# Attention and expert layer: projections in four parts, pieces of the tail placed anew over the steps

### What is the reference?

```python
q, k, v = x @ Wq, x @ Wk, x @ Wv                 # two halves of 32 per head, rope on q and k
a1, a2 = softmax(q1 k1^T * s + mask), softmax(q2 k2^T * s + mask)
out = (a1 - lam * a2) @ v
out = group_norm(out)                            # over time and the 64 channels of a head
x = layernorm(x + (out * gn_w + gn_b) * (1 - LAMBDA_INIT) @ Wo)
w, e = top2(softmax(x @ gate_w.T))
x = layernorm(x + sum_k w_k * ((silu(x @ w_gate[e_k]) * (x @ w_up[e_k])) @ w_down[e_k]))
```

### What does the change do?

The twelve projections of a batch get a step for each of their four parts (before: two halves in neighbouring steps). The rotation (VectorE, and its GpSimd part) stands in the step of the last part (before: one step after the first half), and the copy to the rounded part goes from VectorE to ScalarE, two steps later. The next input is rounded in four pieces of a chunk, one a step from step 27 (before: whole, at steps 31 and 32), and each part waits for its chunk. The eight norm passes stand one a step from step 12 (before: two), and each quarter of the first output projection waits for its own two passes (before: for all eight). Residual add and its statistics stand in neighbouring steps, routing in four steps instead of two, the chunk statistics singly.

```diff
-STARTS = {0: 0, 4: 1, 8: 2, 12: 3, 16: 4, 24: 5, 27: 6, 33: 7, 36: 8, 39: 9, 42: 10, 44: 11}
+FILL_STEPS = [
+    (1, 1, 2, 2),
+    (4, 4, 4, 5),
+    (7, 8, 9, 10),
+    (12, 12, 13, 13),
+    (15, 16, 16, 16),
+    (18, 19, 19, 21),
+    (24, 24, 24, 24),
+    (29, 30, 32, 32),
+    (34, 34, 34, 35),
+    (37, 37, 38, 38),
+    (40, 40, 42, 42),
+    (44, 44, 45, 45),
+]
...
-X_ROUND, X_LOW = 31, 32
-TAIL_PE = {9: [("gn", 0)]}
-OP0 = 16
+X_ROUND = 27
+OPROJ = [14, 17, 18, 20, 21, 22, 23, 25, 26, 27, 28, 29, 30, 31, 32, 33]
+CHUNK_STEPS = [18, 40, 37, 39, 48, 48, 54, 55]
+NORM0 = 12
+DONE = OPROJ[-1]
+TAIL_PE = {9: [("gn", 0)], DONE + 12: [("rank", 0)]}
+for _n, _s in enumerate(OPROJ):
+    TAIL_PE[_s] = [("oproj", _n // 4, _n % 4)]
 for _i in range(NT):
-    for _q in range(4):
-        TAIL_PE[OP0 + 4 * _i + _q] = [("oproj", _i, _q)]
-for _i in range(NT):
-    TAIL_PE[OP0 + 19 + _i] = [("xT", _i)]
...
+    TAIL_PE[DONE + 4 + _i] = [("xT", _i)]
+for _i in range(2):
+    TAIL_PE[DONE + 8 + _i] = [("logits", 0, _i)]
...
 # GpSimd
-                    for idx in fills(s, last, 1):
+                    for idx in fills(s, last, 2):
+                        if SEQ[idx][0] != "v":
+                            low_part(group_no(b, idx), half(b, idx))
+                    for idx in fills(s, last, 0):
                         if SEQ[idx][0] != "v":
                             rope(group_no(b, idx), fill_no(b, idx), SEQ[idx][0])
-                    for idx in fills(s, last, 3):
...
 # TensorE
                 elif kind == "oproj":
                     i, q = task[1], task[2]
+                    if i == 0:
+                        pe.wait_ge(norm_ready, b * FC + 2 * q + 2)
                     if q == 0:
-                        pe.wait_ge(norm_ready, b + 1)
                         tail_bank_free(pe, b, "oproj", i)
...
+            def project(b, first, idx, c):
+                if idx == THIS_BATCH:
+                    pe.wait_ge(xl_ready, (b + 1) * DC + c + 1)
+                if c == 0 and SEQ[idx][0] != "v" and not (first and idx < 2):
+                    pe.wait_ge(w_in[idx % 2], 16 * (b * (NGRP // 2) + idx // 2))
+                fill_part(*SEQ[idx], c, wqk[idx % 2][:], fill_no(b, idx))
...
-                    for idx in fills(s, last, 1):
-                        fill_part(*SEQ[idx], 1, wqk[idx % 2][:], fill_no(b, idx))
+                    for idx, c in parts_of(s, last, False):
+                        project(b, first, idx, c)
                     if not first:
                         for task in TAIL_PE.get(s, []):
                             tail_task(b - 1, 1 - par, task)
-                    for idx in fills(s, last, 0):
...
+                    for idx, c in parts_of(s, last, True):
+                        project(b, first, idx, c)
...
 # ScalarE
-            def round_x(b, src):
-
-                act.wait_ge(xT_in, 16 * (b + 1))
-                nc.scalar.activation(xh[:], src, ACT.Copy).then_inc(xh_ready, 1)
+            def round_x(b, c, src):
+
+                if c == 0:
+                    act.wait_ge(xT_in, 16 * (b + 1))
+                nc.scalar.activation(xh[:, c, :], src, ACT.Copy).then_inc(xh_ready, 1)
+
+            def high_part(n, r2, total):
+
+                at_least(act, stacked[r2], total)
+                apart(act)
+                act.wait_ge(rope_done, n + 1)
+                nc.scalar.activation(parts[r2][:, 0, :], turned[:], ACT.Copy).then_inc(hi_done, 1)
+
+            mine = {10: [("gn", 0)], DONE + 1: [("ln", 0)], DONE + 11: [("wt", 0)]}
             for c in range(FC):
-                mine.setdefault(12 + c // 2, []).append(("norm", c))
...
+                mine.setdefault(NORM0 + c, []).append(("norm", c))
...
-                    if s == X_ROUND and not last:
-                        round_x(b + 1, xl[:].bitcast(F32))
-                    for idx in fills(s, last, 1):
+                    if X_ROUND <= s < X_ROUND + DC and not last:
+                        round_x(b + 1, s - X_ROUND, xl[:, s - X_ROUND, :].bitcast(F32))
+                    for idx in fills(s, last, 2):
+                        if SEQ[idx][0] != "v":
+                            high_part(group_no(b, idx), half(b, idx), stack_total(b, idx) - GROUP_COUNT)
+                    for idx in fills(s, last, 0):
                         if SEQ[idx][0] == "v":
                             take_v(SEQ[idx][1], fill_no(b, idx), (b + 1) * KV)
...
 # VectorE
-            mine = {7: [("gstats", 0)], 10: [("gvar", 0)], 11: [("gaffine", 0)]}
+            mine = {8: [("gstats", 0)], 10: [("gvar", 0)], 11: [("gaffine", 0)], DONE + 2: [("ln", 0)],
+                    DONE + 10: [("route", 0)], DONE + 11: [("picks", 0)], DONE + 12: [("slots", 0)], DONE + 13: [("places", 0)]}
             for i in range(NT):
-                mine.setdefault(OP0 + 4 * i + 3, []).append(("resid", i))
...
+                mine.setdefault(OPROJ[4 * i + 3], []).append(("add", i))
+                mine.setdefault(OPROJ[4 * i + 3] + 1, []).append(("spread", i))
...
-                    for idx in fills(s, last, 3):
-                        if SEQ[idx][0] != "v":
-                            high_part(group_no(b, idx), half(b, idx), stack_total(b, idx) - GROUP_COUNT)
...
-                    for idx in fills(s, last, 1):
+                    for idx in fills(s, last, 0):
                         if SEQ[idx][0] != "v":
                             rotate(group_no(b, idx), fill_no(b, idx), SEQ[idx][0])
-                    if s == X_LOW and not last:
-                        low_x(b + 1, xl[:].bitcast(F32))
...
+                    if X_ROUND < s <= X_ROUND + DC and not last:
+                        low_x(b + 1, s - X_ROUND - 1, xl[:, s - X_ROUND - 1, :].bitcast(F32))
...
```

More of the change, by code:

```diff
@@ L67 @@
 LEAD = len(HEAD)
-STARTS = {0: 0, 4: 1, 8: 2, 12: 3, 16: 4, 24: 5, 27: 6, 33: 7, 36: 8, 39: 9, 42: 10, 44: 11}
+FILL_STEPS = [
[12 more added lines that the diff above has]
+]
 THIS_BATCH = 7
 GROUP_COUNT = 64
-X_ROUND, X_LOW = 31, 32
-TAIL_PE = {9: [("gn", 0)]}
-OP0 = 16
-for _i in range(NT):
-    for _q in range(4):
-        TAIL_PE[OP0 + 4 * _i + _q] = [("oproj", _i, _q)]
-for _i in range(NT):
-    TAIL_PE[OP0 + 19 + _i] = [("xT", _i)]
-TAIL_PE[OP0 + 23] = [("logits", 0, 0)]
-TAIL_PE[OP0 + 24] = [("logits", 0, 1)]
-TAIL_PE[OP0 + 26] = [("rank", 0)]
+X_ROUND = 27
[6 more added lines that the diff above has]
+    TAIL_PE[_s] = [("oproj", _n // 4, _n % 4)]
+for _i in range(NT):
+    TAIL_PE[DONE + 4 + _i] = [("xT", _i)]
+for _i in range(2):
+    TAIL_PE[DONE + 8 + _i] = [("logits", 0, _i)]
 TAIL_ORDER = [("gn", 0)] + [("oproj", i) for i in range(NT)] \
@@ L375, in tile_no, with parts_of @@
             return ((b if s >= lag else b - 1) * KV + sl // NU) * NT + UNITS[sl % NU][0]
+        def parts_of(s, last, new):
+            for idx, at in enumerate(FILL_STEPS):
+                for c in range(DC):
+                    if at[c] == s and (at[0] == s) == new and not (last and idx >= THIS_BATCH):
+                        yield idx, c
         def fills(s, last, lag):
-            for start, idx in STARTS.items():
-                if start == s - lag and not (last and idx >= THIS_BATCH):
+            for idx, at in enumerate(FILL_STEPS):
+                if at[-1] == s - lag and not (last and idx >= THIS_BATCH):
                     yield idx
@@ L518, in body @@
                 for s, kv, u in steps(b, first, last):
-                    for idx in fills(s, last, 1):
+                    for idx in fills(s, last, 2):
+                        if SEQ[idx][0] != "v":
+                            low_part(group_no(b, idx), half(b, idx))
+                    for idx in fills(s, last, 0):
                         if SEQ[idx][0] != "v":
                             rope(group_no(b, idx), fill_no(b, idx), SEQ[idx][0])
-                    for idx in fills(s, last, 3):
-                        if SEQ[idx][0] != "v":
-                            low_part(group_no(b, idx), half(b, idx))
                     if not first and not second:
@@ L562, in _, with fill_part @@
         def _(pe):
-            def fill_part(kind, j, part, w, count):
-                if part == 0:
+            def fill_part(kind, j, c, w, count):
+                if c == 0:
                     at_least(pe, prep_out, count - 1)
                 if kind == "v":
+                    if c % 2 == 1:
+                        return
+                    part = c // 2
                     here = slice((2 * j + part) * P, (2 * j + part + 1) * P)
                     o = prep[:, part * KV * HD:(part + 1) * KV * HD]
[L570 to L573, removed]
-                else:
[L575 to L580, removed]
+                    for d in range(DC):
+                        nc.tensor.matmul(o, xh[:, d, here], wv[:, d, 0, :], start=(d == 0), stop=False)
+                        nc.tensor.matmul(o, xh[:, d, here], wv[:, d, 1, :], start=False, stop=False)
```

(90 more changed lines are left out.)

### What does the profiler show before the change?

One profiled execution on the slowest core, in us unless ns is written; L12 is line 12 of the kernel. 1 busy time (PEld: TensorE's weight loads), 2 busy tenths in 40 slices (PEclk: granted clock), 3 DMA queues, 4 the chain that ended last, 5 costly groups with the idle time before them and its releaser, 6 DMA issues. The chain is left out here.

```text
span 2264.1 us, 37174 instructions
## 1 busy us (share of the span) xinstructions
PE 1808.6 (80%) x9826; PEld 1336.3 (59%) x9827; DVE 1458.3 (64%) x3278; ACT 1129.6 (50%) x3263; POOL 614.6 (27%) x504
## 2 busy tenths in 40 slices
PE   3678898898889879879888888967099999999700
PEld 3455555656655755655655564544099999999600
DVE  2588867878788788787787878751333333333366
ACT  1466756667566575676667766661122222222133
POOL 2222312412231242241232223110542222200165
PEclk7788898899889889799989989988599999999855
DMA  7855534545454463453545455320543333223288
GB/s 262 282 139 152 145 99 140 178 112 149 134 166 120 126 200 114 124 174 103 159 151 147 129 152 168 75 75 19 181 146 112 112 114 120 74 83 98 73 269 269
DMA packets 142837, 319.51 MB, mean 141 GB/s; under 512 B 16704, under 2 KB 19264, under 8 KB 140512
## 3 DMA queue, kind: packets, MB, share of 16 engines
q1 hardware_dynamic: 113280, 241.84, 37.8%
q0 software_dynamic: 14432, 48.64, 6.4%
q10 hardware_dynamic: 14976, 27.27, 3.2%
HBM read 215.97 MB, written 109.05 MB: 144 GB/s over the span
## 5 line engine op out<-in xcount | busy, mean ns | idle before, releaser
L735 ACT ACTIVATE expd<-S,neg_max 128x128 f32<-128x128 f32 (+3 forms) x1024 | 530.7, 534 | 158.7 <-DVE neg_max L878 156.2
L878 DVE TENSOR_REDUCE neg_max<-S 128x2 f32<-128x768 f32 (+3 forms) x384 | 399.7, 1041 | 278.9 <-PE S L598 277.5
L909 DVE SCALAR_TENSOR_TENSOR mixed<-expd,rho 128x384 f32<-128x384 f32 (+3 forms) x512 | 337.2, 678 | 0.3 <-issue 0.3
L747 ACT ACTIVATE probsT<-PTp 128x512 f32<-128x512 f32 (+2 forms) x384 | 203.7, 531 | 254.0 <-PE PTp L609 251.3
L490 POOL TENSOR_TENSOR swapped<-swapped,rope_t 128x512 f32<-128x512 f32 x80 | 103.3, 1291 | 767.2 <-DVE swapped L864 767.2
L594 PE MATMUL S<-kT,qT 128*128 128x256 f32 (+2 forms) x1024 | 285.8, 382 | 27.4 <-DMA qT<-parts_rows 13.4
L609 PE MATMUL PTp<-ident,mixed 128*128 128x128 f32 x1280 | 221.3, 290 | 102.3 <-DVE mixed L909 99.7
L644 PE MATMUL tail<-wo,ctxT 128*128 128x512 f32 x512 | 252.9, 622 | 24.9 <-ACT ctxT L779 22.2
L594 PEld LDWEIGHTS S<-kT,qT 128*128 128x128 f32 x1024 | 165.7, 199 | 127.5 <-issue 82.4
L1311 ACT ACTIVATE xT_hi<-xTp 128x512 fp32r<-128x512 f32 x72 | 43.1, 599 | 359.2 <-DVE yo L1487 348.9
L609 PEld LDWEIGHTS PTp<-ident,mixed 128*128 128x128 f32 x1280 | 145.3, 148 | 126.6 <-DVE mixed L909 123.5
(11 more groups left out here) (206 smaller groups left out, 3631.1 us busy)
## 6 DMA issues: line engine op xcount, KB each, us to landing
qT<-parts_rows SPq DMA_DIRECT2D x256, 256.0 KB, 4.6
parts_rows<-parts SPq DMA_DIRECT2D x160, 256.0 KB, 2.0
wqk<-wqk_split SPq DMA_DIRECT2D x75, 512.0 KB, 5.2
xin<-expert_in_rows SPq DMA_DIRECT2D x72, 256.0 KB, 2.9
expert_out_rows<-yo ACTq DMA_DIRECT2D x72, 256.0 KB, 3.2
kT<-parts_rows SPq DMA_DIRECT2D x64, 256.0 KB, 4.3
x<-in_x SPq DMA_DIRECT2D x8, 1024.0 KB, 7.8
x_rows<-x SPq DMA_DIRECT2D x8, 1024.0 KB, 7.0
```

Source lines behind the costliest of these rows:

```text
L735: ex = nc.scalar.activation(expd[s % 3][:, k * slot:k * slot + w], S[s % 2][:, k * slot:k * slot + w], ACT.Exp, bias=neg_max[s % 3][:, k:k ...
L747: nc.scalar.activation(probsT[i % 2][:, 0:i + 1, half:half + n, pair, :].rearrange("p j a q -> p a j q"), PTp[:, 0:w].rearrange("p (a j q) ...
L878: nc.vector.tensor_reduce(neg_max[s % 3][:, 0:k], v, AX, ALU.max, negate=True).then_inc(max_ready, 1)
L909: ins = nc.vector.scalar_tensor_tensor(out=mixed[sl % 3][:, a * 256:a * 256 + w], in0=e2, scalar=rr[:, i, h:h + 1], in1=e1, op0=ALU.mult, ...
```

### How fast was the old version?

| | before |
|---|---|
| time, median of 3 | 2272.6 us (2266.34 to 2272.91) |
| profiled execution, its own time | 2265.93 us |
| span of that profile | 2264.1 us |
| TensorE busy, matmuls | 1808.6 us (80%) |
| VectorE busy | 1458.3 us (64%) |
| ScalarE busy | 1129.6 us (50%) |
| GpSimd busy | 614.6 us (27%) |
| mean granted TensorE clock | 0.878 of full speed |

### What was predicted before the run?

No engine bounds alone; TensorE, the fullest, loses about 30 us of each 220 us stretch to longer VectorE or ScalarE steps. Gains of 20 and 16 us, together 36 of 2272.6, gave 2237 us, range 2202 to 2270.

### Did it help?

New time over old: 0.9389, so faster.

The kernel takes 2131.33 us (2125.31 to 2136.91) against 2269.97 us (2266.34 to 2272.91) on the same chip: the ratio is 0.9389, with a 95% interval of 0.9356 to 0.9423. The prediction was 2237 us, 36 us gained, with 2202 to 2270 as its range; the gain is 139 us. One of the four executions of a kernel further down, that with 13 products in its waits, was slow (2725.07 us at a mean clock of 0.639): its median of 2212.88 us counts it, the other three have a median of 2210.07 us, and all ratios are of fast executions alone.

The account below looks back on a forecast made before the run.

Parts of the forecast that it names:

- the change removes no matmul: TensorE in steady attention: no products go; the change cuts pieces that make a VectorE step long.
- waits shrinking by 36 us over eight batches: TensorE's waits in attention: 20 us from low part and norm passes, 16 from mixed probabilities and value bank.
- The waits for mixed probabilities and for the value bank: TensorE in attention, 16.3 us a batch: lose a quarter, 32 us over eight batches, half counted, 16 us.
- a removed wait partly returns: TensorE in attention: a wait gone in one step partly returns in the next, so 16 of 32 us counted.
- the waits for the input's low part and for the norm passes: TensorE in attention, 3.6 us a batch: lose about 2.5 a batch, 20 us over eight batches.
- the lumps of a projection on TensorE halved: Projections on TensorE: the change halves their lumps; no separate gain in us given.
- the ten copies: VectorE: ten copies of 0.44 us a batch go to ScalarE, which has room.
- The other side: Pieces one step ahead and ScalarE's copy cost 3 us a batch net: about 2297 us; slower by over 0.3%, chance 0.17.

### Why was the prediction wrong?

**The main cause.** The kernel became 139 us faster mainly because the same products run at full clock more of the time. In the steady part a batch went from 184.7 to 166.6 us; TensorE's busy time for the same number of products fell from 160.6 to 148.4 us (12.2) and its idle time from 24.1 to 18.2 us (5.9), while the stretches at half clock went from 35.5 to 8.2 us a batch. That the clock does this, and not the moved pieces as such, is shown with the old schedule left as it was and 13 products of no use put into its waits: 4.1 us a batch were then left at half clock, TensorE's own products took 146.6 us a batch and the kernel 2212.9 us instead of 2270.5.

**The step that failed.** The prediction said that the change removes no matmul and then counted only waits: each was worth its own length, and the 160.6 us of products a batch were a constant. They were not: they fell by 12.2 us a batch, a term that the prediction put at nothing. It had granted clocks of 0.89 and 0.92 in the rows of busy time and made nothing of them. In this kernel waits on TensorE have a second price: at the wait of 2.7 us for the value bank (which VectorE empties only behind rotation and routing), the clock fell to its half level 0.3 to 0.6 us after the wait began in four of five batches, and 10.9 us a batch in the wait and the steps behind it were at half clock. Not each such stretch comes of a wait: with 28 unused products in the waits, 4.1 us a batch stayed at half clock, half of it behind the first eight logit products with next to no idle time ahead.

The Trainium skill, page "TensorE: Matmul & The Clock Gate", section "HAM oscillation — how this bites in real kernels", reckons the penalty of throttled time at half of it. The runs come near it: with 28 products in the old schedule's waits the half-clock time fell by 31.4 us a batch and the other products by 14.9, which is 0.47 us for each; from before to after it is 12.2 for 27.3, or 0.45.

**What held.** The prediction had waits shrinking by 36 us over eight batches, 4.5 a batch; idle time fell by 5.9. The waits for mixed probabilities and for the value bank were to lose a quarter and give half of that back; they went from 16.7 to 9.1 us a batch (83.7 to 45.5 us in five batches), and longer or new waits for exponentials, a query transfer and the residual add took 4.6 of it back (from 3.5 to 26.5 us in five). That a removed wait partly returns was right, and the size of the idle term was nearly so. Of the waits for the input's low part and for the norm passes, 2.5 us a batch were to go; 2.4 went, the first whole (9.3 us in five batches) and the second in part (9.6 to 6.7).

**A reading that was off.** The prediction had the lumps of a projection on TensorE halved. By the diff one projection of the twelve, that at steps 7 to 10, has a step for each part; four have three or four parts in one step, where two stood before. And the load that left VectorE was 10.8 us a batch, not the ten copies' 4.4 alone: the small instruction for the mixing factor fell from 19.6 to 13.0 us a batch.

**The other side.** The fear was that pieces one step ahead of their user, and a ScalarE copy that waits for GpSimd, would cost 3 us a batch. The copy takes 0.63 us where VectorE's took 0.44, and ScalarE's busy time rose by 4.9 us a batch, to 126.3 of 166.6. The wait for exponentials grew by 1.5 us a batch, and the new one for a query transfer takes 2.0; whether the copy is behind either wasn't told apart. With everything but the projections moved the query transfer cost 0.3 us a batch, with the projections alone 0.4.

**Which pieces.** Moving the logits two steps later and the routing with what follows it three, and nothing else, gave 54 us. The new steps of the projections alone gave 87, everything but the projections 126. They add up to more than the whole because several pieces made one lump: rotation and routing stood in the same VectorE step, and with either moved away (the routing together with the logits) the half clock around it (10.9 us a batch) is gone. In the steady part the projections add next to nothing to the rest: 167.2 us a batch without them, 166.6 with them.

### What carries over to other kernels?

Before a wait of TensorE is priced, compare the granted clock and the busy time for the same number of products: where the clock is below full, a wait costs its length, and the half-clock time that comes with it costs close to half of itself again (0.45 to 0.47 here). When engines run in program order step by step, look for the step in which two lumps of one engine meet, here 1.4 us of rotation and 3.2 us of routing; moving one of them can be worth more than making either cheaper. Look also at what TensorE itself runs where the clock falls, here the logit products. To see what the clock is worth in a given schedule, fill its waits with products that nobody uses and count the others.

### What did the runs show of the hardware that was not expected?

Adding 13 products a batch to the unchanged schedule made it 2.5% faster, and 28 still made it 1.05% faster, with the granted clock at 0.99 in both; the 28 took 11.9 us a batch more than the 13 (24.9 against 13.0) and filled only 6.8 us more of idle time. With no wait of TensorE over 2.75 us in the steady part, and products between the waits, the clock still stood at its half level for a fifth of a batch (35.5 of 184.7 us). A stretch of 6.5 us in which TensorE was busy all the time had a mean clock of 0.79. With the waits filled, the clock fell about 1 us behind the first eight logit products (1.95 us together) in three of five batches, with 0.15 us of idle time in the 6 us before. And VectorE's instruction for the mixing factor took over 0.5 us instead of about 0.2 in 45 of 240 cases before the change and in 13 after it, each time beginning while GpSimd ran an elementwise instruction.
